# Two expert stages: the down-projection turned round to f32r products, with the gates as broadcast rows

**Profile.** The page is one execution under the profiler, slowest core; times in us unless marked ns, Lnnn a source line. Parts: engine busy times, 40 slices in busy tenths (PEclk is TensorE's granted clock), DMA queues, the critical chain, the costliest instruction groups (busy, mean ns, idle before and its releaser), DMA issues. The chain is left out here.

```text
span 1540.1 us, 24536 instructions
## 1 busy us (share of the span) xinstructions
PE 1191.7 (77%) x8066; PEld 911.8 (59%) x8066; DVE 790.1 (51%) x2640; ACT 611.4 (40%) x1407; POOL 351.8 (23%) x442
## 2 busy tenths in 40 slices
PE   4763469999999689999753867422888759999998
PEld 3542235666666579999741434321444348899997
DVE  3556625777777561111376864485777484111111
ACT  1325415555555334434222542102455543444442
POOL 1120004666667520000050005470000050000000
PEclk9885658999999979999876998665899959999999
DMA  4240000000000000000226200017111000000000
GB/s 134 66 182 0 27 0 1 1 1 1 1 1 2 1 1 1 0 0 0 98 95 203 88 24 0 1 43 213 52 50 49 2 1 1 1 0 0 0 0 27
DMA packets 48668, 52.77 MB, mean 34 GB/s; under 512 B 6532, under 2 KB 43415, under 8 KB 47200
## 3 DMA queue, kind: packets, MB, share of 16 engines
q1 hardware_dynamic: 48592, 51.83, 10.6%
HBM read 37.69 MB, written 14.91 MB: 34 GB/s over the span
## 5 line engine op out<-in xcount | busy, mean ns | idle before, releaser
L1113 DVE SCALAR_TENSOR_TENSOR x_stream<-bank,e_gate_now,x_stream 128x128 f32 x288 | 81.1, 345 | 357.9 <-PE bank L1159 338.5
L1141 ACT ACTIVATE e_h<-bank,w_L_b 128x512 f32<-128x512 f32 x160 | 106.4, 688 | 152.3 <-PE bank L1191 152.2
L1644 ACT ACTIVATE L_prob<-bank 128x512 f32<-128x512 f32 x192 | 112.6, 603 | 117.3 <-PE bank L1684 115.8
L1159 PE MATMUL bank<-w_L_W,e_h 128*128 128x128 f32 x1280 | 155.3, 280 | 4.8 <-DVE x_stream L1113 2.8
L1159 PEld LDWEIGHTS bank<-w_L_W,e_h 128*128 128x128 f32 x1280 | 152.1, 195 | 9.5 <-DVE x_stream L1113 3.2
L1613 DVE TENSOR_REDUCE L_nmax<-bank 128x2 f32<-128x512 f32 x192 | 123.1, 684 | 26.9 <-PE bank L1674 25.7
L1674 PE MATMUL bank<-L_ks,L_qs 128*128 128x256 bf16 x384 | 81.4, 299 | 53.7 <-DMA L_ks<-L_stack 44.2
L1141 ACT ACTIVATE e_h<-bank 128x512 f32<-128x512 f32 x128 | 76.4, 598 | 114.6 <-PE bank L1191 108.5
L1189 PE MATMUL bank<-e_x_high,e_first_high 128*128 x288 | 119.9, 416 | 1.0 <-DVEq L1090 1.0
L1159 PEld LDWEIGHTS bank<-down_w,e_h 128*128 128x128 f32 x1024 | 118.6, 192 | 2.2
L872 ACT ACTIVATE ca_prob<-ca_sm,ca_mx 128x128 f32<-128x128 f32 (+1 forms) x256 | 113.0, 447 | 16.1 <-DVE ca_mx L829 16.1
(11 more groups left out here) (338 smaller groups left out, 2179.2 us busy)
## 6 DMA issues: line engine op xcount, KB each, us to landing
L_stack<-L_parts SPq DMA_DIRECT2D x48, 256.0 KB, 3.0
w_L_W<-in_L_W SPq DMA_DIRECT2D x2, 2560.0 KB, 11.5
L_qs<-L_stack SPq DMA_DIRECT2D x8, 432.0 KB
L_ks<-L_stack SPq DMA_DIRECT2D x8, 432.0 KB
L_qs<-L_stack SPq DMA_DIRECT2D x8, 396.0 KB
L_ks<-L_stack SPq DMA_DIRECT2D x8, 396.0 KB
up_w<-in_L_up_w SPq DMA_DIRECT2D x1, 2048.0 KB, 9.0
down_w<-in_L_down_w SPq DMA_DIRECT2D x1, 2048.0 KB, 13.5
```

Source lines behind the costliest of these rows:

```text
L1113: ins = nc.vector.scalar_tensor_tensor(xt, k.bank[DOWNS[e % ND]][:, t * P:(t + 1) * P], gate_now[:, t, e:e + 1], xt, ALU.mult, ALU.add)
L1141: nc.scalar.activation(h[e % 2][:, c, :], k.bank[UPS[u % NU]][:], act_fn, bias=w["L3_b1"][:, u:u + 1] if bias else 0.0).then_inc(act_r, 1)
L1159: ins = nc.tensor.matmul(o, h[e % 2][:, c, t * P:(t + 1) * P], second[:, e, c * P:(c + 1) * P], start=(c == 0), stop=(c == 3 and not gated))
L1644: nc.scalar.activation(flat(prob[h % NP][:]), k.bank[BE[h % 2]][:], ACT.Exp, scale=SCALE).then_inc(ex_r, 1)
```

**Old kernel.**

| what | value |
|---|---|
| median of three runs (lowest, highest) | 1539.01 us (1537.61, 1539.67) |
| the profiled execution: its own time, its span | 1541.98 us, 1540.1 us |
| busy, whole span: TensorE, VectorE, ScalarE, GpSimd | 77%, 51%, 40%, 23% |
| mean granted TensorE clock | 0.879 |
| 600 to 640 us (in `e1`), of 40 us: TensorE, VectorE, ScalarE, GpSimd busy | 40.00, 6.94, 15.94, 0.00 |
| 1340 to 1380 us (in `e3`), of 40 us: the same four | 40.00, 6.76, 17.35, 0.00 |
| granted TensorE clock in these two stretches | 1.00, 1.00 |
| instructions in the span | 24536 |

**Computes.**

```python
def _L1_ffn_ref(x, router_w, up_w, down_w):          # 8 experts, 4 of them gated in
    routing_weights = jax.nn.softmax(jnp.einsum('bsd,de->bse', x, router_w), axis=-1)
    topk_weights, topk_indices = jax.lax.top_k(routing_weights, K)
    topk_weights = topk_weights / jnp.sum(topk_weights, axis=-1, keepdims=True)
    h = jax.nn.gelu(jnp.einsum('bsd,edh->bseh', x, up_w))          # h: 512 wide
    expert_outputs = jnp.einsum('bseh,ehd->bsed', h, down_w)
    gathered = jnp.take_along_axis(expert_outputs, topk_indices[:, :, :, None], axis=2)
    return jnp.sum(topk_weights[:, :, :, None] * gathered, axis=2)

def _L3_ffn_ref(u, g_shared, W1_s, b1_s, W2_s, b2_s, g_routed, W1_r, b1_r, W2_r, b2_r, centroids):
    def _experts_mlp(x, g, W1, b1, W2, b2):
        h = jnp.einsum('btc,ech->bteh', _rmsnorm(x, g), W1) + b1
        h = jax.nn.gelu(h, approximate=False)
        return jnp.einsum('bteh,ehc->btec', h, W2) + b2
    h_s = _experts_mlp(u, g_shared, W1_s, b1_s, W2_s, b2_s).sum(axis=-2)       # 2 shared experts
    scores = jax.nn.sigmoid(u @ centroids)                                     # 8 routed, 2 gated in
    gpk, i_topk = jax.lax.top_k(scores, K)
    gk = gpk / scores.sum(axis=-1, keepdims=True)
    routed_all = _experts_mlp(u, g_routed, W1_r, b1_r, W2_r, b2_r)
    ...
    return u + h_s + h_r

x = x + _L1_ffn_ref(_layernorm(x, axis=-1), ...)
...
x = x + _L3_ffn_ref(_layernorm(x, axis=-1), ...)
```

**Patch.** The hidden layer too is split into two f32r parts. The down-projection then keeps the weights stationary and runs twelve matmuls 512 columns wide, with channels on the partitions; ScalarE runs the activation twice on each chunk (once to f32, once to f32r), and VectorE subtracts one from the other for the low part. Since tokens now lie along the free axis, the gates are stored to DRAM and loaded as rows that are broadcast to all partitions; VectorE multiplies and adds into an accumulator in two instructions, and after each turn TensorE turns the accumulator back. The weights of an expert come in through a ring of two raw buffers inside the stage: four experts are split ahead of the first unit, the others behind the units of the first turn. The loads of whole weights (`up_w`, `down_w`, `L3_W1`, `L3_W2`) are gone. The input is split turn by turn, the shared experts go first, loops are unrolled, and some SBUF is freed earlier.

```diff
+    UPS, DOWNS, XTS, GATES, BACK = (2, 3, 6, 0), (4, 5), (0, 7), 1, 7
+    ORDER = list(range(RE, E)) + list(range(RE))
+    UNITS = [(i, e) for i in range(TURNS) for e in ORDER]
+    EARLY, RAW = 2, 2
...
+            @block.sync
+            def _(sp):
+                def load(at):
+                    if at >= RAW:
+                        sp.wait_ge(w_low, 2 * (at - RAW) + 2)
+                    for j, source in enumerate((raw_first, raw_second)):
+                        sp.dma_start(raw[at % RAW][:, j, :], source[:, ORDER[at], :]).then_inc(raw_in[at % RAW], 16)
+
+                for at in range(RAW + EARLY + 1):
+                    load(at)
+                sp.wait_ge(gT_r, 1)
+                for j in range(TURNS):
+                    sp.dma_start(row_of_gates[:, j * N:(j + 1) * N], gateT[j * GP:(j + 1) * GP, :]).then_inc(stored, 16)
+                sp.wait_ge(stored, 16 * TURNS)
+                for n, (i, e) in enumerate(UNITS):
+                    if n >= 1 and n + RAW + EARLY < E:
+                        load(n + RAW + EARLY)
+                    if e >= RE:
+                        continue
+                    m = ROUTED.index(n)
+                    if m >= NG:
+                        sp.wait_ge(done, ROUTED[m - NG] + 1)
+                    sp.dma_start(gate_row[m % NG][:], row_of_gates[e, i * N:(i + 1) * N].partition_broadcast(P)).then_inc(rows_in[m % NG], 16)
+
+            def lows(pool, at):
+                e = ORDER[at]
+                for j, (high, low) in enumerate(((first_high, first_low), (second_high, second_low))):
+                    pool.wait_ge(w_high, 2 * at + j + 1)
+                    nc.gpsimd.tensor_tensor(low[:, e, :], raw[at % RAW][:, j, :], as_f32(high[:, e, :]), ALU.subtract).then_inc(w_low, 1)
...
-                with pool.Fori(0, E) as e:
-                    pool.wait_ge(w_high, e + 1)
-                    of = lambda x: flat(x[:, bass.ds(e, 1), :])
-                    nc.gpsimd.tensor_tensor(of(first_low), of(first), as_f32(of(first_high)), ALU.subtract).then_inc(w_low, 1)
+                for at in range(EARLY):
+                    lows(pool, at)
+                for n in range(len(UNITS)):
+                    if n + EARLY < E:
+                        pool.wait_ge(high_r, 4 * n + 4)
+                        lows(pool, n + EARLY)
...
+            def low_halves(v, n):
+                for c in range(4):
+                    v.wait_ge(high_r, 4 * n + c + 1)
+                    nc.vector.tensor_tensor(h_low[n % 2][:, c, :], h[n % 2][:, c, :], as_f32(h_high[n % 2][:, c, :]), ALU.subtract).then_inc(low_r, 1)
+
+            def evict(v, order, n):
...
+                    v.wait_ge(rows_in[m % NG], 16 * (m // NG + 1))
+                    order.mark(nc.vector.scalar_tensor_tensor(mine if opening else scaled, out, offset, gate_row[m % NG][:], ALU.add, ALU.mult))
+                    order.settle()
+                    if not opening:
+                        order.mark(nc.vector.tensor_tensor(mine, mine, scaled, ALU.add))
+                        order.settle()
...
+                split(v, order, 0)
+                gates(v, order)
...
+                for n, (i, e) in enumerate(UNITS):
+                    low_halves(v, n)
+                    if n >= 1:
+                        evict(v, order, n - 1)
+                    if n % E == 1 and i >= 1:
+                        join(v, i - 1)
+                    if n % E == 2 and i + 1 < TURNS:
+                        split(v, order, i + 1)
...
+                def highs(act, at):
+                    e = ORDER[at]
+                    act.wait_ge(raw_in[at % RAW], 32 * (at // RAW + 1))
+                    for j, high in enumerate((first_high, second_high)):
+                        nc.scalar.copy(high[:, e, :], raw[at % RAW][:, j, :]).then_inc(w_high, 1)
+
+                for at in range(RAW + EARLY):
+                    highs(act, at)
...
-                            nc.scalar.activation(h[e % 2][:, c, :], k.bank[UPS[u % NU]][:], act_fn, bias=w["L3_b1"][:, u:u + 1] if bias else 0.0).then_inc(act_r, 1)
+                for n, (i, e) in enumerate(UNITS):
+                    if n == 1:
+                        act.wait_ge(gT_ps, 1)
+                        nc.scalar.copy(gateT[:], k.bank[GATES][:]).then_inc(gT_r, 1)
+                    for c in range(4):
+                        act.wait_ge(up_ps, 4 * n + c + 1)
+                        if n >= 2 and c == 0:
+                            act.wait_ge(dn_ps, n - 1)
+                        u = e * 4 + c
+                        hidden, offset = k.bank[UPS[(4 * n + c) % NU]][:], w["L3_b1"][:, u:u + 1] if bias else 0.0
+                        nc.scalar.activation(h[n % 2][:, c, :], hidden, act_fn, bias=offset)
+                        nc.scalar.activation(h_high[n % 2][:, c, :], hidden, act_fn, bias=offset).then_inc(high_r, 1)
+                    if n + RAW + EARLY < E:
+                        highs(act, n + RAW + EARLY)
...
-                for t in range(T):
-                    o = k.bank[DOWNS[e % ND]][:, t * P:(t + 1) * P]
-                    for c in range(4):
-                        ins = nc.tensor.matmul(o, h[e % 2][:, c, t * P:(t + 1) * P], second[:, e, c * P:(c + 1) * P], start=(c == 0), stop=(c == 3 and not gated))
-                    if gated:
-                        ins = nc.tensor.matmul(o, gateT[:, t * P:(t + 1) * P], w["L3_b2"][:], start=False, stop=True)
+                for c in range(4):
+                    pe.wait_ge(high_r, 4 * n + c + 1)
+                    high, low = second_high[:, e, c * P:(c + 1) * P], second_low[:, e, c * P:(c + 1) * P]
+                    nc.tensor.matmul(out, low, h_high[n % 2][:, c, :], start=(c == 0), stop=False)
+                    nc.tensor.matmul(out, high, h_high[n % 2][:, c, :], start=False, stop=False)
+                for c in range(4):
+                    pe.wait_ge(low_r, 4 * n + c + 1)
+                    ins = nc.tensor.matmul(out, second_high[:, e, c * P:(c + 1) * P], h_low[n % 2][:, c, :], start=False, stop=(c == 3))
                 ins.then_inc(dn_ps, 1)
...
+                for n, (i, e) in enumerate(UNITS):
+                    up(pe, n)
+                    if n == 0:
+                        pe.wait_ge(gate_r, 2)
+                        for j in range(TURNS):
                             for t in range(T):
+                                ins = nc.tensor.matmul(k.bank[GATES][j * GP:(j + 1) * GP, t * P:(t + 1) * P], gate[:, j * T + t, :], w["ident"][:], start=True, stop=True, tile_position=(0, j * GP))
+                        ins.then_inc(gT_ps, 1)
+                    if n % E == 1 and i >= 1:
+                        turned_back(pe, i - 1)
+                    if n >= 1:
+                        down(pe, n - 1)
+                down(pe, len(UNITS) - 1)
+                turned_back(pe, TURNS - 1)
```

More of the change, by code:

```diff
@@ L67, in __init__ @@
         self.norms_split = 0
-        self.rest, self.layer2, self.layer1, self.layer0 = ExitStack(), ExitStack(), ExitStack(), ExitStack()
+        self.rest, self.layer2, self.layer1, self.attention1, self.layer0 = (ExitStack() for _ in range(5))
         self.w = {}
@@ L123, in stage_setup @@
              "L3_centroids", "L3_g", "L3_b1", "L3_b2", "prefix"]
[L124 removed]
+    second = ["L1_router", "L1_WQ", "L1_WK", "L1_WV", "L1_WO", "L1_bQ", "L1_bK", "L1_bV", "L1_bO",
               "causal", "iota_k", "fix_pick"]
@@ L127, in stage_setup @@
     k.later = later + second
[L128 to L131, removed]
+    in_rest = [n for n in later if n == "L2_bias" or n.startswith(("L3_w", "L3_bq", "L3_bk", "L3_bv", "L3_bo"))]
+    in_layer2 = [n for n in kept + later if n.startswith("L2_") and n not in in_rest]
     w["minus_half"] = k.sb("minus_half", [P, NT])
     w["eps"], w["eps_rms"] = k.sb("eps", [P, NT]), k.sb("eps_rms", [P, NT])
[L134 to L137, removed]
+    for n in [n for n in kept + later if n not in in_rest + in_layer2]:
+        w[n] = k.sb("w_" + n, list(k.d[n].shape), k.d[n].dtype)
+    for n in in_rest:
+        w[n] = k.sb("w_" + n, list(k.d[n].shape), k.d[n].dtype, k.rest)
+    w["fourier"] = k.sb("fourier", [P, P], F32, k.rest)
+    w["mask_bytes"] = k.sb("mask_bytes", [P, B * L], U8, k.rest)
+    for n in in_layer2:
+        w[n] = k.sb("w_" + n, list(k.d[n].shape), k.d[n].dtype, k.layer2)
+    w["sa"] = k.sb("sa", [P, P], F32, k.layer2)
+    w["sa_bias"] = k.sb("sa_bias", [P, P], F32, k.layer2)
+    n_small = 16 * (1 + len(kept + first))
+    w["lens"], w["lens_int"] = k.sb("lens", [P, B], F32, k.layer1), k.sb("lens_int", [P, B], I32, k.layer1)
     for n in second:
-        w[n] = k.sb("w_" + n, list(k.d[n].shape), k.d[n].dtype, k.layer1)
-    for n in ("up_w", "down_w"):
-        w[n] = k.sb(n, [P, 8, 512], F32, k.layer1)
+        w[n] = k.sb("w_" + n, list(k.d[n].shape), k.d[n].dtype, k.layer1 if n == "L1_router" else k.attention1)
     for n in first:
@@ L955, in _, with stage_experts @@
                         tensor_unit(pe, unit)
```

(176 more changed lines are left out.)

42 lines of the change are left out of this document (17 added, 25 removed).

**Effect.** The kernel now needs 0.84% more time.

The changed kernel took 1552.24 us, the median of four runs (1550.94 to 1552.95), beside 1539.34 us for the kernel before (1537.61 to 1540.55). The ratio is 1.0084, with a 95% interval of 1.0066 to 1.0101: slower by 0.8%.

A forecast was written before the change was run, and what follows sets the result against it. TensorE was taken to bound both stages; 64 us saved, 59 us lost in the first turns and about 16 us of further costs sum to +11, giving 1550 us, 8 in 10 between 1529 and 1572.

The forecast's parts named there:

- TensorE's saving: Both expert stages: a unit falls from 6.31 to about 5.5 us, 0.83 less, 60 us over 72 units.
- The doubled work of ScalarE and VectorE: Each unit: ScalarE's activations at most 5.5 us, VectorE's work near 4.2; both just under TensorE in the steady state.
- The starved units: First turns: 12.9 us a unit instead of 5.5; first of each stage hidden behind gates, eight remain, 59 us.
- The smaller costs: Both stages: dropped gate matmuls and transposes save about 4 us; gate turning, input splits and longer tails cost about 16.
- The other side: First turns: a unit takes 11 us, fourth layer's units start sooner, near 1530 us; faster by over 0.2%, chance 0.25.

**Why the prediction was right.**

The forecast was 1550 us, by a saving of TensorE that starved first turns nearly cancel; 1552.24 us were measured, for that reason. A unit is one expert on 512 tokens, and a turn all experts on the same 512 tokens.

**The main cause.** The down-projection in f32r did save what its shape promised, and the way in which the weights are brought in gave nearly all of it back. In the first turn of a stage a closed ring of waits sets the pace: GpSimd subtracts low parts of weights only when a unit's activations are done, the next load waits for the buffer that these subtractions free, and ScalarE casts what was loaded before it starts the next unit's activations. In eight units of the first turns ScalarE so waited 55.4 us for raw weights (21.2 in the first expert stage, 34.2 in the last). With GpSimd's wait for the activations taken away the waits were 5.8 us and the kernel took 1503.46 us, 2.35% below the kernel before; with a third raw buffer it took 1502.36 us; with GpSimd's subtractions behind the units made twice, 1579.3 us. So with the ring open the change is worth some 38 us against the kernel before, and the closed ring costs some 49.

**TensorE's saving.** The forecast was 0.83 us less for a unit, 60 us for 72 units. Measured: 5.44 us instead of 6.31, 0.87 less, 62.6 us. The Trainium skill, "FP8 and Floating Point Precision", section "TensorE Precision Notes", says that true f32 takes four passes through the array. The trace has that ratio between f32 and f32r, of which the section says nothing: sixteen f32 matmuls of 128 columns took 3.57 us, 0.223 each, and an f32r matmul of four times the columns takes 0.23.

**The doubled work of ScalarE and VectorE.** The forecast was that both stay just under TensorE, at most 5.5 and near 4.2 us in a unit. VectorE: 30.57 us busy of 40, 4.16 in 5.44. ScalarE had more room than the forecast gave it: activations that stand ready start every 0.57 us with a bias (every 0.48 without), although one is recorded as 0.69 (0.60), so eight take about 4.6 us and not 5.5. The Trainium skill, "ScalarE: Activation LUTs", section "What ACT_TABLE_LOAD costs", gives 93 ns for a bias that is a column operand and an overlap of 93 ns between neighbours; the trace has the first (0.57 less 0.48) and a slightly larger overlap, 0.12.

**The starved units.** The forecast was 12.9 us for one, ten of them, the first of each stage hidden behind the gates, and 8 x 7.4 = 59 us in all. Measured between the ends of the units' last activations: 12.3 us for the last two of the first stage (11.7 for the one before), and 12.3 to 12.8 in the last stage; the eight took 36.3 and 63.1 us, 55.9 above eight steady units. The parts were off in opposite directions: GpSimd's two subtractions took 3.0 to 3.5 us in these units where 2.5 were forecast, and a unit's own activations 4.0 us in the first stage and 4.7 in the last where about 5 were forecast; from the last subtraction to the cast, which holds the load, 3.2 to 3.7 us went by where 3.5 to 4.3 were forecast. The first of each stage was hidden as forecast: in the first stage the casts ended at 572.1 us, and the copy of the turned gates for which ScalarE waits next started at 573.0.

**The smaller costs.** The forecast was 4 us gained (gate products and transposes that go) and 16 lost: 4 in each stage for turning the gates round ahead of the second unit, 4 for splits of the input between units, 2 in each stage for a longer tail; 12 net. The two stages changed by +6.4 us together in the spans, and -62.6 + 55.9 leaves 13.1 for all the rest. The sum came out, but not its parts, and that was luck. The splits between units cost nothing that shows: behind the starved units the period stays at 5.44 us, and at 5.9 in the units in which an accumulator is turned back. The head of a stage cost more than the turning. TensorE takes the second unit's up-projection only after the turning, and so stood idle until VectorE had worked out the gates, 5.22 us in the first stage and 8.10 in the last, before 4.5 us of turning (timeline of TensorE in the changed kernel):

```profile
568.52 4.45 PE L1290 MATMUL bank<-w_ident,e_gate 128*32 128x128 f32 x32 [5.22 <-DVE e_gate L1089]
...
1284.97 4.50 PE L1290 MATMUL bank<-w_ident,e_gate 128*32 128x128 f32 x32 [8.10 <-DVE e_gate L1089]
```

In the kernel before, the second unit's up-projection and the first down-projection do not wait for the gates. The first down-projection of the first stage now starts 42.9 us after the stage's own start, where it was 28.9. Part of this is that the gates' first instruction on VectorE starts 3.9 us later than before (558.53 against 554.46 us, the stage itself 0.15 later), since ScalarE copies the transposed input only when it has cast the third and fourth expert, whose loads wait for GpSimd (idle for 6.95 us ahead of the cast at 546.08). What an up-projection ahead of the turning would give back was not tried.

**The other side.** The way to a faster kernel that was named had two halves. A starved unit of 11 us did not come about. In the last stage VectorE did begin to rank the gates 10 us sooner, as named (34.6 instead of 44.6 us from the start of the stage), but the first down-projection, which now stands behind the gates, started at 50.6 instead of 36.8 us. With the ring open the kernel did end much faster.

**What stays open.** 2.6 us of the difference lie between the two expert stages, in code that the change does not touch (472.89 against 470.29 us; 472.3 to 475.8 in the three kernels with the ring opened or lengthened). TensorE's idle time ahead of the first matmuls of a head in the last attention, put down to a load of stacked rows, grew from 53.7 to 58.4 us, and the stores of these rows landed in a median of 3.5 instead of 3.0 us. The other three kernels have 57.8 to 58.5 us there as well. Why was not tried.

**What to carry to other kernels.**

When a buffer ring is fed by the work that it feeds, follow one buffer round: who frees it, what releases that engine, and whether that release lies behind the very work that waits for the load. If it does, the loop runs at the sum of its links however idle each engine is, and one buffer more, or one wait earlier, opens it. A gain on the bottleneck engine should be judged in the steady state and in the first turn apart: here the total hid 0.87 us gained in each of 72 units and 7 us lost in each of eight.

**What the runs showed of the hardware that was not expected.**

GpSimd and VectorE hold each other up, but only in some pairs. GpSimd's subtraction of 128x512 took 1.26 us by itself, and the first of a pair 1.79 in the median of the changed kernel. The other way round, in the first expert stage, the small product of ranks and values took 1.25 us on VectorE where the kernel before has 0.29. The timeline of VectorE in the changed kernel:

```profile
564.43 1.22 DVE L1079 TENSOR_REDUCE e_rank<-e_above 128x128 f32<-128x1024 f32 x1
565.69 0.56 DVE L1081 TENSOR_SCALAR e_rank<-e_rank 128x128 f32<-128x128 f32 x1
566.28 1.25 DVE L1083 TENSOR_TENSOR e_rank<-e_rank,e_val 128x128 f32<-128x128 f32 x1
...
1282.49 1.17 DVE L1081 TENSOR_SCALAR e_rank<-e_rank 128x128 f32<-128x128 f32 x1
```

The timeline of GpSimd at the same times:

```profile
564.90 1.27 POOL L1026 TENSOR_TENSOR e_first_low<-e_raw,e_first_high 128x512 fp32r<-128x512 f32 x1 [20.18 <-ACT e_h_high L1222]
566.12 1.27 POOL L1026 TENSOR_TENSOR e_second_low<-e_raw,e_second_high 128x512 fp32r<-128x512 f32 x1
...
1282.31 1.26 POOL L1026 TENSOR_TENSOR e_second_low<-e_raw,e_second_high 128x512 fp32r<-128x512 f32 x1
```

The reduction, with one input, ran at its usual 1.22 us beside the first subtraction; the product, with two inputs in SBUF, ended at 567.53 us, just after the second subtraction (567.39). The Trainium skill, "SBUF — State Buffer", section "Who interferes with whom", says that a VectorE instruction with two SBUF inputs contends with a GpSimd instruction that reads SBUF, and that whichever starts first blocks the other for its whole length. The trace agrees: 1.25 us instead of 0.29 where GpSimd was first, and some 0.5 us added to GpSimd's 1.26 where VectorE's subtraction, 0.69 us long, was first. One input alone does not keep an instruction of VectorE out of it: the one between the two (TENSOR_SCALAR), with one input in SBUF, took 0.56 us there and 1.17 in the last expert stage, where it ended at 1283.66 us just after GpSimd's subtraction (1283.57); the kernel before has 0.23 for it in both stages.

TensorE's clock followed the starvation and did not cause it. In the last stage the granted clock was 0.78 from 1320 to 1360 us, within the starved units, and 1.00 once the units ran steadily. In the starved units the up-projection's matmuls come every 0.43 us, at the lower level of 1.2 GHz, and every 0.23 at 2.4 GHz; at 1342.16 us TensorE had waited 4.86 us for ScalarE before the first of them, so the slower rate was not what the units waited for.
